# Another order of loads, splits and dummy matmuls in the head of an eight-core transformer block

### Which function is being tuned?

```python
x = L0_attn_x                                  # (4, 1024, 512) f32
x = x + 0.5 * ffn(layernorm(x), ...)           # stage 1, first half
x = x + attn(layernorm(x), ...)                # K, V, Q with a running sum over tokens, then SwiGLU
x = x + 0.5 * ffn(layernorm(x), ...)           # tail

def ffn(x, W, b, lora_A, lora_B, gate_w, gate_b):   # x: (tokens, 512)
    base = x @ W.T + b                              # W (512, 512)
    logits = x @ gate_w.T + gate_b                  # 8 experts
    top, idx = top_k(logits, 2); gates = softmax(top)
    xA = einsum('nd,erd->ner', x, lora_A)           # 8 experts of rank 16
    delta = take(einsum('ner,eor->neo', xA, lora_B), idx)
    return base + sum(delta * gates)
```

### Which lines change?

The load order becomes tile 0, LoRA-A, tile 1, W in four transfers, LoRA-B, tile 2, the first half of K, tile 3, and so on; before it was tiles 0, 1, 2, LoRA-A, W in two transfers, LoRA-B. LoRA-A still comes in one transfer, and is split in two parts. The pieces are staged at fixed places, so that only the second K, V or Q loads named in `STAGE_AFTER` wait for a place. The products of W for tiles 0 and 1 are cut by quarters of the contraction (`Whh0` to `Whh3` and so on). VectorE makes the normalized rows of tiles 0 to 2 in place of ScalarE. Twelve dummy words become eleven, and stand in other places. The lists of VectorE, ScalarE, GpSimd and SyncE are reordered; in `PE_TAIL` and `DVE_TAIL` only line breaks move.

```diff
-PIECE_END = [KT * AG, KT * AG + HALF, O_B, O_K] + [O_K + (i + 1) * HALF for i in range((RES - O_K) // HALF)]
+PIECE_END = [HALF // D * AG, KT * AG] + [KT * AG + (kt + 1) * D for kt in range(KT)] + [O_K]
+PIECE_END += [O_K + (i + 1) * HALF for i in range((RES - O_K) // HALF)]
-STAGING = 4
-DVE_PIECES = (0, 1, 5, 7, len(PIECE) - 1)
+W_PIECE, B_PIECE = 2, 2 + KT
+K_PIECE, V_PIECE, Q_PIECE = (B_PIECE + 1 + 2 * i for i in range(3))
+STAGE_AT = [("raw0", 0), ("raw0", PIECE_END[0])] + [("skip", kt * D) for kt in range(KT)] + [("raw1", 0)]
+STAGE_AT += [("raw0", 0), ("raw1", D), ("body", 0), ("body", HALF), ("raw0", 0), ("raw1", D)]
+STAGE_AFTER = {K_PIECE: 1, Q_PIECE: K_PIECE, Q_PIECE + 1: K_PIECE + 1}
+DVE_PIECES = (0, 1, 3, 5, 9, 10, 12)
 PE_STAGE1 = (
-    "warm:0 warm:1 warm:2 warm:3 warm:4 T1:0 warm:5 warm:6 T1:1 warm:7 warm:8 warm:9 warm:10 warm:11 AGh:0  "
-    "AGl:0 Whha:0 AGh:1 T1:2 AGl:1 Whhb:0 Wlha:0 Wlhb:0 Whla:0 TG:0 Whh:1 Wlh:1 Whlb:0 WBh:0 WBl:0 TG:1  "
-    "Whl:1 WBh:1 WBl:1 Bhh:2 Ahh:2 Bhl:2 T1:3 T2:0 Blh:2 Ahl:2 Alh:2 Bhh:3 Bhl:3 Khha:0 Ahh:3 Ahl:3 Alh:3  "
+    "warm:0 warm:1 warm:2 warm:3 warm:5 T1:0 warm:7 warm:4 AGh:0 warm:8 warm:6 AGl:0 Whh0:0 T1:1 Wlh0:0 Wlh1:0 "
+    "Whl0:0 Whh1:0 Whl1:0 warm:9 warm:10 Whh3:0 Whh0:1 Wlh1:1 AGh:1 AGl:1 TG:0 Wlh2:0 Whl0:1 Whl1:1 Whh1:1 Whl3:0 "
+    "Wlh2:1 Whh2:0 Wlh0:1 Whl3:1 Wlh3:0 Whl2:0 WBh:0 WBl:0 T1:2 Whh3:1 Wlh3:1 Whl2:1 Whh2:1 TG:1 Bhh:2 Bhl:2 "
+    "WBh:1 Ahh:2 Ahl:2 WBl:1 Blh:2 T1:3 T2:0 Alh:2 Bhh:3 Khha:0 Ahh:3 Bhl:3 Ahl:3 Vhha:0 Khla:0 TG:2 Klhb:0 "
...
 DVE_STAGE1 = (
-    "st1:0 st1:1 st1:2 T1lo:0 T1lo:1 lo:0 lo:1 choice:0 gating:0 choice:1 TGlo:0 gating:1 st1:3 TGlo:1 x1:0  "
-    "st2:0 T1lo:2 x1:1 st2:1 st1:4 T1lo:3 T2lo:0 choice:2 gating:2 lo:5 TGlo:2 x1:2 st2:2 T1lo:4 lo:7  "
+    "st1:0 norm1:0 lo:0 lo:1 T1lo:0 st1:1 norm1:1 choice:0 lo:3 T1lo:1 gating:0 lo:5 st1:2 TGlo:0 norm1:2 "
+    "choice:1 gating:1 x1:0 st1:3 st2:0 TGlo:1 T1lo:2 x1:1 st2:1 choice:2 T1lo:3 gating:2 T2lo:0 lo:9 TGlo:2 "
...
 ACT_STAGE1 = (
-    "norm1:0 T1hi:0 norm1:1 T1hi:1 hi:0 hi:1 norm1:2 hi:2 ex:0 hi:3 TGhi:0 ex:1 TGhi:1 T1hi:2 hi:4 norm1:3  "
-    "norm2:0 hi:5 T1hi:3 T2hi:0 hi:6 ex:2 norm1:4 norm2:1 TGhi:2 hi:7 T1hi:4 ksq:0 ex:3 norm2:2 T2hi:1 hi:8  "
+    "hi:0 hi:1 T1hi:0 hi:2 hi:3 ex:0 T1hi:1 hi:4 hi:5 hi:6 TGhi:0 hi:7 ex:1 T1hi:2 TGhi:1 norm1:3 hi:8 norm2:0 "
+    "T1hi:3 T2hi:0 ex:2 hi:9 hi:10 norm2:1 TGhi:2 norm1:4 ex:3 T1hi:4 ksq:0 TGhi:3 kexp:0 norm2:2 T2hi:1 hi:11 "
...
 POOL_STAGE1 = (
-    "rstd1:0 rstd1:1 rstd1:2 lo:2 bias:0 lo:3 resid1:0 resid1:1 resid1:2 lo:4 resid1:3 lo:6 rstd2:0 rstd1:3  "
+    "rstd1:0 lo:2 rstd1:1 lo:4 lo:6 bias:0 resid1:0 resid1:1 resid1:2 rstd1:2 lo:7 rstd1:3 lo:8 rstd2:0 rstd1:4 "
...
 SP_STAGE1 = (
-    "x:0 x:1 x:2 piece:0 piece:1 piece:2 gbias:0 piece:3 const:0 bias:0 x:3 piece:4 piece:5 piece:6 x:4  "
-    "piece:7 piece:8 piece:9 x:5 x:6 x:7 rec:0 rec:1")
+    "x:0 lora:0 x:1 const:0 piece:2 gbias:0 piece:3 piece:4 piece:5 bias:0 piece:6 x:2 piece:7 x:3 piece:8 "
+    "piece:9 x:4 piece:10 piece:11 x:6 x:5 piece:12 x:7 rec:0 rec:1")
...
+            elif name == "lora":
+                sp.dma_start(raw[0][:, 0:KT * AG], resident[:, 0:KT * AG]).then_inc(staged[1], 16)
...
             for kt in range(KT):
+                if n == 0 and kt % 2 == 0:
+                    pe.wait_ge(S["res_hi_ready"], kt // 2 + 1)
+                    piece_lo_wait(pe, kt // 2)
                 w, cols = ag_cols(kt)
...
+                if matrix == "W" and half:
+                    pe_weight_wait(pe, kind, W_PIECE + int(half))
...
+        def dve_norm1(dve, n):
+            dve.wait_ge(S["stats1"], n + 1)
+            if n:
+                dve.wait_ge(S["t_done1"], n)
+            dve.tensor_scalar(norm[1][:, :], x0[n % len(x0)][:, :], mv_of[1][n % 2][:, 0:1], -1.0,
+                              ALU.subtract, ALU.mult).then_inc(S["norm1"], 1)
```

More of the change, by code:

```diff
@@ L120 @@
 PE_TAIL = (
[4 rows of a table removed]
[4 rows of a table added]
 DVE_TAIL = (
-    "x2:0 st:0 norm:0 x2:1 st:1 Tlo:0 norm:1 x2:2 st:2 norm:2 choice:0 Tlo:1 Tlo:2 x2:3 st:3 norm:3 gating:0  "
-    "choice:1 gating:1 TGlo:0 Tlo:3 choice:2 gating:2 TGlo:1 choice:3 gating:3 x3:0 x3:1 TGlo:2 TGlo:3 x3:2  "
-    "x3:3 x3:4")
+    "x2:0 st:0 norm:0 x2:1 st:1 Tlo:0 norm:1 x2:2 st:2 norm:2 choice:0 Tlo:1 Tlo:2 x2:3 st:3 norm:3 gating:0 "
+    "choice:1 gating:1 TGlo:0 Tlo:3 choice:2 gating:2 TGlo:1 choice:3 gating:3 x3:0 x3:1 TGlo:2 TGlo:3 x3:2 x3:3 "
+    "x3:4")
 ACT_TAIL = (
@@ L312, in build_program @@
         x_loaded = [sem(f"x{i}_loaded") for i in range(len(x0))]
-        staged = [sem(f"staged{i}") for i in range(STAGING)]
+        staged = [sem(f"staged{i}") for i in range(len(PIECE))]
         raw_loaded = [sem(f"raw{i}_loaded") for i in range(2)]
         out_stored = sem("out_stored")
-        staging = [raw[0], raw[1], skip_all, body_all]
+        staging = {"raw0": raw[0], "raw1": raw[1], "skip": skip_all, "body": body_all}
         def piece_in(part, i):
-            if i > 2:
+            if i >= B_PIECE:
                 a, b = PIECE[i]
@@ L323, in piece_in @@
             blocks = res[:, part, 0:O_B].rearrange("p (k c) -> p k c", k=KT)
-            return blocks[:, :, 0:AG] if i == 0 else blocks[:, (i - 1) * KT // 2:i * KT // 2, AG:AGW]
+            if i >= W_PIECE:
+                return blocks[:, i - W_PIECE, AG:AGW]
+            return blocks[:, i * KT // 2:(i + 1) * KT // 2, 0:AG]
         def staged_piece(i):
[L327 to L331, removed]
+            (a, b), (name, at) = PIECE[i], STAGE_AT[i]
+            rows = staging[name][:, at:at + b - a]
+            return rows if i >= W_PIECE else rows.rearrange("p (k c) -> p k c", k=KT // 2)
         def apart(eng):
@@ L418, in sp_piece @@
         def sp_piece(sp, i):
[L419 to L423, removed]
+            if i in STAGE_AFTER:
+                sp.wait_ge(S["res_hi_ready"], STAGE_AFTER[i] + 1)
+                for earlier in range(STAGE_AFTER[i] + 1):
+                    if i == K_PIECE or earlier == STAGE_AFTER[i]:
+                        piece_lo_wait(sp, earlier)
+            (a, b), (name, at) = PIECE[i], STAGE_AT[i]
+            sp.dma_start(staging[name][:, at:at + b - a], resident[:, a:b]).then_inc(staged[i], 16)
         def sp_record(sp, f):
@@ L547, in pe_bank_free, with pe_weight_wait @@
                     pe.wait_ge(S["eq_ready"], m)
+        def pe_weight_wait(pe, kind, piece):
+            if kind == "hl":
+                piece_lo_wait(pe, piece)
+            else:
+                pe.wait_ge(S["res_hi_ready"], piece + 1)
         def pe_stage1(pe, name, n):
@@ L560, in pe_stage1 @@
             elif name == "AGh":
-                if n == 0:
-                    pe.wait_ge(S["res_hi_ready"], 1)
-                    piece_lo_wait(pe, 0)
                 pe_lora_a_hi(pe, 1, n)
@@ L581, in pe_stage1 @@
                 matrix, kind, half = name[0], name[1:3], name[3:]
-                kts = {"": range(KT), "a": range(KT // 2), "b": range(KT // 2, KT)}[half]
+                kts = {"": range(KT), "a": range(KT // 2), "b": range(KT // 2, KT),
+                       **{str(kt): range(kt, kt + 1) for kt in range(KT)}}[half]
                 if kind == "hh" and half in ("", "a"):
                     pe_bank_free(pe, matrix, n)
[L585 to L590, removed]
+                if matrix == "W" and half:
+                    pe_weight_wait(pe, kind, W_PIECE + int(half))
+                elif n == 0 or n == PRE and matrix == "Q":
+                    pe_weight_wait(pe, kind, {"K": K_PIECE, "V": V_PIECE, "Q": Q_PIECE}[matrix] + (half == "b"))
                 k = 1 if matrix == "W" else 2
@@ L611, in pe_stage1 @@
                 if n == 0:
-                    pe.wait_ge(S["res_hi_ready"], 4)
-                    piece_lo_wait(pe, 3)
+                    pe.wait_ge(S["res_hi_ready"], B_PIECE + 1)
+                    piece_lo_wait(pe, B_PIECE)
                 pe_lora_b(pe, 1, n, 0)
@@ L789, in act_piece @@
         def act_piece(act, i):
-            act.wait_ge(staged[i % STAGING], 16 * (i // STAGING + 1))
+            act.wait_ge(staged[max(i, 1)], 16)
             act_hi(act, piece_in(0, i), staged_piece(i), "res_hi_ready")
@@ L1064, in dve_stage1 @@
                 dve_stats(dve, 1, n, x0[n % len(x0)][:, :])
+            elif name == "norm1":
+                dve_norm1(dve, n)
             elif name == "T1lo":
```

### What does the profiler show before the change?

How to read it: one execution, slowest core, us unless ns; L and a number is a source line. 1 busy time by engine, 2 the same in 40 slices (tenths; PEclk the granted TensorE clock), 3 DMA queues, 4 the chain that set the end, 5 groups by cost and what they waited for, 6 DMA issues and landing times.

```text
span 271.1 us, 4134 instructions; the slowest of 8 cores (270.0 to 271.1 us)
## 1 busy us (share of the span) xinstructions
PE 266.9 (98%) x1393; PEld 227.5 (84%) x1393; DVE 169.0 (62%) x404; ACT 110.4 (41%) x207; POOL 86.7 (32%) x161
## 2 busy tenths in 40 slices
PE   8999999999999999999999999999999999999996
PEld 7979998888888988899888888888888888888885
DVE  3678687562878878978733553435544553378973
ACT  2737564452456565566532343332442441112110
POOL 4299879686654564600000000000000000018300
DMA  6987411006001100303333312334222300000003
GB/s 161 272 230 159 145 49 40 0 2 231 2 2 52 64 2 1 117 2 115 118 116 118 116 23 96 116 116 116 58 68 109 116 2 0 1 0 2 0 39 116
DMA packets 6067, 20.98 MB, mean 77 GB/s; under 512 B 928, under 2 KB 1184, under 8 KB 6048
## 3 DMA queue, kind: packets, MB, share of 16 engines
q1 hardware_dynamic: 6048, 20.73, 24.9%
HBM read 19.68 MB, written 1.05 MB: 76 GB/s over the span
## 4 chain that ended last, share of the span: by engine, by line
PE 98%; issue 0%; ACT 0%; POOL 0%; DVE 0%; POOLq 0%
PE bank_pair L476 16%; PE side_b L476 8%; PE bank_u L476 8%; PE bank_pair L685 4%; PE bank_pair L688 4%; PE bank_pair L686 4%; PE bank_g L456 3%; PE bank_pair L456 3%; PE bank_u L456 3%; PE bank_pair L458 3%; PE side_b L458 3%; PE side_b L456 3%; PE bank_u L458 3%; PE bank_g L458 3%; PE bank_pair L457 3%; PE bank_u L457 3%
## 5 line engine op out<-in xcount | busy, mean ns | idle before, releaser
L1314 POOL TENSOR_TENSOR skip<-skip,half_bias 128x512 f32<-128x512 f32 x4 | 5.1, 1291 | 126.8 <-DVE body_tok L956 126.8
L476 PE MATMUL bank_pair<-res,xt_hi 128*128 128x512 f32 (+2 forms) x160 | 35.1, 352 | 0.0
L476 PEld LDWEIGHTS bank_pair<-res,xt_hi 128*128 128x128 f32 x160 | 26.1, 188 | 3.1 <-DVE x L1084 0.5
L933 DVE TENSOR_TENSOR res<-raw,res 128x512 fp32r<-128x512 f32 (+2 forms) x34 | 24.0, 734 | 1.7 <-ACT res L787 1.7
L787 ACT ACTIVATE res<-raw 128x512 fp32r<-128x512 f32 (+2 forms) x36 | 23.4, 683 | 0.0
L1157 DVE SCALAR_TENSOR_TENSOR hid<-hid,bank_pair 128x512 f32<-128x512 f32 x8 | 5.5, 688 | 22.3 <-ACT hid L911 22.2
L476 PE MATMUL bank_pair<-res,xt_lo 128*128 128x512 f32 (+2 forms) x80 | 18.3, 350 | 0.0
L787 ACT ACTIVATE h_hi<-hid 128x512 fp32r<-128x512 f32 x12 | 7.6, 634 | 24.5 <-DVE hid L1163 24.5
L476 PE MATMUL side_b<-res,xt_hi 128*128 128x512 f32 x64 | 17.3, 400 | 0.0
L476 PE MATMUL bank_u<-res,xt_hi 128*128 128x512 f32 x64 | 17.3, 400 | 0.0
L1157 DVE SCALAR_TENSOR_TENSOR hid<-hid,bank_g 128x512 f32<-128x512 f32 x8 | 5.5, 687 | 18.5 <-ACT hid L911 18.4
(11 more groups left out here) (330 smaller groups left out, 744.1 us busy)
## 6 DMA issues: line engine op xcount, KB each, us to landing
raw<-stream SPq DMA_DIRECT2D x16, 768.0 KB, 5.1
raw<-resident SPq DMA_DIRECT2D x5, 512.0 KB, 5.0
x<-x_rows SPq DMA_DIRECT2D x8, 256.0 KB, 3.6
skip<-resident SPq DMA_DIRECT2D x2, 512.0 KB, 6.9
out_rows<-skip SPq DMA_DIRECT2D x3, 256.0 KB, 2.1
body_tok<-resident SPq DMA_DIRECT2D x1, 512.0 KB, 5.3
raw<-resident SPq DMA_DIRECT2D x1, 272.0 KB, 6.2
body_tok<-resident SPq DMA_DIRECT2D x1, 256.0 KB, 9.4
```

What stands on the lines that cost most here:

```text
L476: last = pe.matmul(acc, part[:, kt * P:(kt + 1) * P], res[:, weight, o + kt * step:o + kt * step + width], start=kind == "hh" and kt == 0, ...
L933: dve.tensor_tensor(lo, src, f32(hi), ALU.subtract).then_inc(S[ready], 1)
```

### What were the times without the change?

| what | value |
|---|---|
| time, median of 3 runs | 272.73 us (272.66 to 272.87) |
| profiled execution: span of the slowest core | 271.1 us (cores 270.0 to 271.1) |
| profiled execution: its own time | not listed apart from the three runs |
| TensorE busy | 266.9 us, 98% |
| weight loads busy | 227.5 us, 84% |
| VectorE busy | 169.0 us, 62% |
| ScalarE busy | 110.4 us, 41% |
| GpSimd busy | 86.7 us, 32% |
| granted TensorE clock | 1.000 on all cores |

### What was expected?

TensorE was taken to bound the kernel, its matmuls gapless from 11 us, so only the head could gain: about 0.65 us less 0.3 us of new waits, 0.35 us gained, giving 272.4 us, range 271.8 to 273.4.

### Did it help?

Run time went up by 0.52%.

The changed kernel takes 274.23 us (median of 4 runs, 273.86 to 274.36) against 272.76 us before (4 runs): ratio 1.0052, 95% interval 1.0038 to 1.0067. It is slower by 1.47 us.

What follows compares the result with a forecast made beforehand.

Steps and rivals of the forecast that it cites:

- new short waits: TensorE waiting for W's quarters' split parts, with GpSimd's 512-column subtractions at 1.29 us and VectorE taking three normalizations; 0.3 us lost.
- one dummy word fewer: In TensorE's head, ahead of 11.03 us: eleven dummy words instead of twelve, one word being 4 records, 0.45 us.
- a 0.19 us wait gone: In TensorE's head: the one wait of before, for tile 1's normalized rows, disappears, a gain of 0.19 us.
- I count 0.3 us lost to such waits: TensorE's new short waits, from W's quarter splits and VectorE's added normalizations, taken off the 0.65 us gain.
- The rival: Strongest way to slower: VectorE late from added work, TensorE waiting over 1 us together, 273.5 us; slower by over 0.2%: 0.23.
- The gain forecast in front: Ahead of TensorE's gapless matmuls: at most about 0.65 us, less 0.3 us of new waits, so 0.35 us gained.
- the bound of 0.65 us: The most TensorE's head can give, from one dummy word (0.45 us) and the 0.19 us wait, however early W's quarters come.
- That tile 2 would come in time although it is loaded after W: In the DMA order tile 2 follows W and bias, but its transposes are asked for later too, at about 17.5 us.

### Why was the prediction wrong?

The prediction was that TensorE would lose about 0.3 us in new short waits and win 0.65 us from one dummy word fewer and a 0.19 us wait gone, ending at 272.4 us in a range up to 273.4. The kernel took 274.23 us against 272.76.

**The main cause.** The change puts VectorE's subtractions that split W and its new normalizations at the same moments as GpSimd's operations, and of two such operations the second waits inside its own instruction. In one execution of the changed kernel two cores had spans of 270.4 and 270.5 us ("early", as good as before) and six had 271.8 to 272.2 us ("late"). On a late core the low part of W's fourth quarter began 0.05 us behind GpSimd's split of LoRA-B and took 1.79 us instead of 0.68. The normalization of tile 2 then fell behind the start of GpSimd's bias additions and took 1.17 us instead of 0.54, and x1 of tile 0 (the rows that leave the first half of stage 1) began at 20.06 us instead of 18.68. TensorE, which takes its list in order, stood first for tile 1's gated rows and then for x1: from its last product of W for tile 1 to its product of tile 2 it took 1.60 us on the late core and 0.49 us on an early core of the same execution, 1.11 us more. A further collision, tile 1's normalization (0.49 us alone, up to 1.58 us) with GpSimd's split of W's first quarter, gave TensorE a wait of up to 0.9 us, on an early core too.

The proof is by removal: with VectorE forced ahead of GpSimd in two places (tile 1's normalization ahead of the split of W's first quarter, the split of W's fourth quarter ahead of LoRA-B's), and not one normalization taken from it, the kernel took 272.84 us, level with before (ratio 1.0001, 0.9992 to 1.0011). With VectorE ahead only in the split of the fourth quarter it took 273.38 us. With GpSimd forced ahead there, no core was early and it took 273.94 us.

Not every operation of VectorE was held: x1, with one input in PSUM and one in SBUF, kept its 0.75 us at 18.68 us inside GpSimd's additions of 16.03 to 19.88 us.

The Trainium skill, page "SBUF — State Buffer", section "Who interferes with whom", says that VectorE and GpSimd share one pair of SBUF ports, that an instruction of VectorE with two SBUF inputs contends with a GpSimd instruction that reads SBUF, that one of VectorE in a two-port mode, which `tensor_scalar` can enter, contends with GpSimd as well, and that the order of issue decides who stands still. This case's rows agree: the split was 0.68 us on VectorE and GpSimd's 1.75 us where VectorE began 0.08 us ahead, and they were 1.79 and 1.29 us where GpSimd began 0.05 us ahead; the normalization, a `tensor_scalar`, took 1.54 us where it began 0.01 us behind GpSimd's split.

**The step that failed: "I count 0.3 us lost to such waits".** No row stood behind that 0.3. TensorE's three waits on a late core are 0.84, 0.27 and 0.56 us, 1.7 us in all, and the place of the last one cost 1.11 us, more than its idle time. The count took GpSimd's split of 512 columns at the 1.29 us that it needs alone, and gave VectorE's operations no time for standing behind GpSimd. The kernel before had the warning in its trace: a GpSimd operation on one column took 1.20 us while VectorE's 1.22 us split ran, and 0.19 us at 32.45 without one.

```profile
28.28 1.22 DVE L933 TENSOR_TENSOR res<-raw,res 128x1024 fp32r<-128x1024 f32 x1
28.34 1.20 POOL L1231 TENSOR_SCALAR ve<-mv 128x1 f32<-128x1 f32 x1
32.45 0.19 POOL L1231 TENSOR_SCALAR ve<-mv 128x1 f32<-128x1 f32 x1
```

**The rival was the right one, for half of its reason.** "VectorE delivers gating and x1 late under its added normalizations and two W splits" is what happened, for over 1 us of waits, but it was given 273.5 us, and all that was slower by over 0.2% a chance of 0.23. Its reason was load, and load alone does not do it: with all three normalizations still on VectorE and the two orders forced, the kernel was level with before. The W splits were hardly added load: before, VectorE split 1024 columns of W in one piece, 1.23 us at 11.14 us (two quarters take 2 x 0.68 us), while GpSimd stood idle up to 13.85 us; new is that they run beside GpSimd's. Load has a share all the same: with the normalizations back on ScalarE the split of W's fourth quarter still took 1.78 us on one core, but that core's span stayed at 270.5 us, and the kernel took 272.43 us, 0.41 us less than with the two orders forced.

**The gain forecast in front was about right in size.** With the three normalizations back on ScalarE and everything else of the change kept, the kernel took 272.43 us against 272.71 before on that chip, 0.28 us less, where 0.35 had been forecast. The ratio is 0.9991 with an interval of 0.9982 to 1.0001, so that a gain is there at all is likely and not shown. It lies within the bound of 0.65 us: the dummies are 4 records fewer (1389 PE records instead of 1393), tile 0's transposes start at 5.77 us instead of 5.90, and LoRA-A's earlier landing moved LoRA-A's product. The 0.19 us wait that was to go was read on one core; the other seven cores of before waited 0.31 to 1.24 us for the same kind of rows. That tile 2 would come in time although it is loaded after W held too: its transposes, expected at about 17.5 us, began at 18.36 us with no wait ahead of them.

**The slowest core counts.** The prediction read one core and took it for the kernel. The early kind has spans of 270.4 to 270.5 us, as good as before. But a start that differs by 0.1 us turns the order, and among eight cores at least two were late in every run.

### What carries over to other kernels?

Before moving elementwise work to VectorE, lay its rows beside GpSimd's in time. Where VectorE's operation is of a kind that was held here (a subtraction of two SBUF tensors, a `tensor_scalar` from SBUF to SBUF) and GpSimd's reads SBUF, add GpSimd's remaining time to VectorE's duration, and ask which next wait of TensorE lies behind it. A long row is a wait too, and one late row can lead into the next collision: compare durations of one instruction across cores and moments, not only the idle column. When cores of one execution fall into two groups of spans, find the first instruction whose duration differs between a core of each; that pair is an experiment already made, and a semaphore that forces either order tests it cheaply.

### What did the runs show of the hardware that was not expected?

An operation kept waiting did not need its whole own time after the release. GpSimd's split ended at 8.67 + 1.27 = 9.94 us and VectorE's normalization at 8.68 + 1.54 = 10.22, 0.28 us later, where it takes 0.49 us alone. VectorE's split ended at 13.66 + 1.79 = 15.45 us, 0.55 us after GpSimd's (13.61 + 1.29 = 14.90), where it takes 0.68 us alone.

Part of the loss lies outside the spans. The time minus the largest span, averaged over the runs, is 1.85 us before, 2.15 us with the change, 2.16 us in both runs that force VectorE ahead with all normalizations on it, 2.03 us with only tile 2's moved to ScalarE and nothing forced, and 1.80 us in the two runs with all on ScalarE; but 1.80 us too where GpSimd was forced ahead with all on VectorE. So of the 1.47 us about 1.1 are in the largest span (270.9 to 272.0 us) and 0.3 outside it. What makes these 0.3 us was not found, and no run was made for it.
